# Logits of a second attention layer in pairs of 64-row tiles over three banks, with the tail pieces of each batch moved

### Which function is being tuned?

```python
qkv = x @ qkv_w.T + qkv_b                      # x: layernorm(h), (8, 164, 256)
q, k, v = ...                                  # (8, 16 heads, 164, 16) each
logits = einsum('bhqd,bhkd->bhqk', q, k) / 4
logits = logits - softplus(decay_alpha)[:, None, None] * abs(pos_q - pos_k)
attn = softmax(logits, axis=-1)
out = einsum('bhqk,bhkd->bhqd', attn, v)
h = h + (out.transpose(0, 2, 1, 3).reshape(8, 164, 256) @ out_w.T + out_b)
```

### What was edited?

A half's 128 feature rows are now two groups of 64 rows, of four heads each. A unit is a half, a tile of 82 queries, a group and two heads: 16 units for each batch instead of 12. Its logits are a product over 64 rows in the row tile at 0 or 64, and the two units of a pair, one for each group, are issued one after the other, into different ones of the banks 4, 5 and 2. The masked keys hold four copies of each half instead of eight, made by one operation for the batch. The ring has 8 buffers of two heads instead of 4 of three, and a unit's probabilities are turned four units after its logits instead of two. Queries move from bank 2 to bank 0, the row sums from bank 2 to bank 3. The pieces of the neighbouring batches stand at other units in the programs of TensorE, ScalarE and VectorE, and the values of a batch are computed within its own units instead of the batch before's. In TensorE's program the pieces stood at units 0 (turn4), 2 (router), 3 (mix1 of b-1), 4 (turn1), 5 (sums1), 6 (keys1), 7 and 8 (project_out1), 9 (queries1), 10 (mix1 of b) and 11 (values1 of b+1) of 12; they now stand at the pairs that begin with unit 2 (turn4, values1 of b), 4 (mix1 of b-1, router), 6 (turn1), 8 (sums1), 10 (keys1), 12 (queries1, project_out1) and 14 (mix1 of b) of 16.

```diff
-        kb = [ednf[:, i * KC * HH * T:(i + 1) * KC * HH * T].rearrange("p (c h t) -> p c h t", c=KC, h=HH) for i in range(2)]
+        kb = [ednf[:, i * KC * GH * T:(i + 1) * KC * GH * T].rearrange("p (c k t) -> p c k t", c=KC, k=GH) for i in range(2)]
+        ring = [ednf[:, FFC * GN + i * 2 * T:FFC * GN + (i + 1) * 2 * T].rearrange("p (k t) -> p k t", k=2) for i in range(8)]
...
-        UNITS1 = [(half, t, n, min(3, HH - n)) for half in range(KC) for t in range(NT) for n in range(0, HH, 3)]
+        UNITS1 = [(half, t, g, n) for half in range(KC) for t in range(NT) for n in range(0, GH, 2) for g in range(2)]
         NU1 = len(UNITS1)
+        RING = 8
+        LAG = 4
+        LOGITS = [(4, 5, 2)[u % 3] for u in range(NU1 - 1)] + [5]
+        FREED = [u - max([w for w in range(u) if LOGITS[w] == LOGITS[u]] or [w - NU1 for w in range(NU1) if LOGITS[w] == LOGITS[u]]) - 1 for u in range(NU1)]
...
             def logits1(b, p, u):
-                half, t, n, w = UNITS1[u]
+                half, t, g, n = UNITS1[u]
+                rows = slice(64 * g, 64 * g + 64)
                 if u == 0:
                     pe.wait_ge(s_q1, 2 * b + 2)
-                if u % (NU1 // 2) == 0:
-                    pe.wait_ge(s_kb, 2 * b + half + 1)
-                since(pe, s_min, NU1 * b + u - 1)
-                mm(bank[4 + u % 2][0:TT, 0:w * T], q1[p][:, half, t * TT:(t + 1) * TT], kb[p][:, half, n:n + w, :],
-                   start=True, stop=True).then_inc(s_sps, 1)
+                    pe.wait_ge(s_kb, b + 1)
+                since(pe, s_min, NU1 * b + u - FREED[u])
+                mm(bank[LOGITS[u]][0:TT, 0:2 * T], q1[p][rows, half, t * TT:(t + 1) * TT], kb[p][rows, half, n:n + 2, :],
+                   start=True, stop=True, tile_position=(64 * g, 0)).then_inc(s_sps, 1)
...
             def step1(b, p, first=False, second=False, final=False):
-                for u in range(NU1):
-                    logits1(b, p, u)
+                for u in range(0, NU1, 2):
+                    logits1(b, p, u)
+                    logits1(b, p, u + 1)
...
             def probs_turned(b, u):
-                nc.scalar.copy(pT[half][0:TT, :, n:n + w, t * TT:(t + 1) * TT],
-                               bank[6 + u % 2][0:TT, 0:NT * w * TT].rearrange("p (k h q) -> p k h q", k=NT, h=w)).then_inc(s_pt[1], 1)
+                nc.scalar.copy(pT[half][0:TT, :, GH * g + n:GH * g + n + 2, t * TT:(t + 1) * TT],
+                               bank[6 + u % 2][0:TT, 0:NT * 2 * TT].rearrange("p (k h q) -> p k h q", k=NT, h=2)).then_inc(s_pt[1], 1)
...
             def least(b, u):
-                since(dve, s_ptps, NU1 * b + u - 3)
+                since(dve, s_ptps, NU1 * b + u - RING + 1)
...
-                for half in range(KC if b else 0):
-                    g.tensor_tensor(kb[p][:, half, :, :], ksb1[:, half:half + 1, :].to_broadcast([P, HH, T]),
-                                    hmask[:, :].unsqueeze(2).to_broadcast([P, HH, T]), ALU.mult).then_inc(s_kb, 1)
+                if b > 0:
+                    g.tensor_tensor(kb[p], ksb1.unsqueeze(2).to_broadcast([P, KC, GH, T]),
+                                    gmask[:, :].unsqueeze(1).unsqueeze(3).to_broadcast([P, KC, GH, T]), ALU.mult).then_inc(s_kb, 1)
```

More of the change, by code:

```diff
@@ L13 @@
 HH = HEADS // KC
+GH = HH // 2
 PC = 6
@@ L76, in early_fusion_kernel @@
         hmask = sb("hmask", [P, HH])
+        gmask = sb("gmask", [P, HH // 2])
         cmask = sb("cmask", [TT, 2, CH], i32)
@@ L221, in early_fusion_kernel @@
         pT = [carve(NT, HH, T) for i in range(2)]
-        ring = [carve(3, T) for i in range(4)]
         q1 = [carve(KC, T) for i in range(2)]
@@ L368, in _ @@
                 sp.dma_start(rawdown[n], a["edn"][:, n, :, :]).then_inc(s_down, 16)
-            for dst, src in ((arow, "alpha"), (b1c, "b1"), (b2c, "b2")):
+            for dst, src in ((arow, "alpha"), (b1c, "b1"), (b2c, "b2"), (gmask, "gmask")):
                 sp.dma_start(dst[:, :], a[src]).then_inc(s_l1c, 16)
@@ L711, in _ @@
             pe.wait_ge(s_w1in, 64)
-            pe.wait_ge(s_l1c, 16 * 7)
+            pe.wait_ge(s_l1c, 16 * 8)
             def turn1(b):
@@ L732, in queries1 @@
             def queries1(b):
-                since(pe, s_rbs, b - 1)
+                pe.wait_ge(s_k1, b + 1)
                 for o in range(KC):
@@ L736, in queries1 @@
                         for i, (kw, kx) in enumerate(PRODUCTS):
-                            last = mm(bank[2][:, o * T:(o + 1) * T], wqp[:, c, o * P:(o + 1) * P, kw], xnTp[:, kx, c, :],
+                            last = mm(bank[0][:, o * T:(o + 1) * T], wqp[:, c, o * P:(o + 1) * P, kw], xnTp[:, kx, c, :],
                                       start=(c == 0 and i == 0), stop=(c == KC - 1 and i == 2))
@@ L765, in turn_probs @@
                 for kt in range(NT):
-                    for i in range(w):
-                        last = nc.tensor.transpose(bank[6 + u % 2][0:TT, (kt * w + i) * TT:(kt * w + i + 1) * TT],
-                                                   ring[u % 4][0:TT, i, kt * TT:(kt + 1) * TT], ident[0:TT, 0:TT])
+                    for j in range(2):
+                        last = nc.tensor.transpose(bank[6 + u % 2][0:TT, (kt * 2 + j) * TT:(kt * 2 + j + 1) * TT],
+                                                   ring[u % RING][0:TT, j, kt * TT:(kt + 1) * TT], ident[0:TT, 0:TT])
                 last.then_inc(s_ptps, 1)
@@ L800, in mix1, with sums1 @@
                 last.then_inc(s_pv1, 1)
-            def sums1(b):
+            def sums1(b, final=False):
                 pe.wait_ge(s_rspread, b + 1)
+                pe.wait_ge(s_v1, b + 1 if final else b + 2)
                 for half in range(KC):
                     for t in range(NT):
-                        last = mm(bank[2][:, half * T + t * TT:half * T + (t + 1) * TT],
+                        last = mm(bank[3][:, half * T + t * TT:half * T + (t + 1) * TT],
                                   rspread[0:TT, t, half * P:(half + 1) * P],
@@ L822, in step1 @@
             def step1(b, p, first=False, second=False, final=False):
-                for u in range(NU1):
+                for u in range(0, NU1, 2):
                     logits1(b, p, u)
-                    if first and u == 1:
+                    logits1(b, p, u + 1)
+                    if first and u == 0:
                         shared_down(GR - 1)
                         pe.wait_ge(s_hsh, 2 * GR)
[L829 to L834, removed]
-                            turn4(b - 2)
-                        elif u == 2:
-                            router(b - 2)
[L838 to L843, removed]
+                    for w in (u - LAG, u + 1 - LAG):
+                        if w >= 0:
+                            turn_probs(b, w)
+                        elif not first:
+                            turn_probs(b - 1, NU1 + w)
+                    if u == 2:
+                        if not (first or second):
+                            turn4(b - 2)
+                        values1(b, 0)
+                        values1(b, 1)
+                    elif u == 4:
+                        if not first:
+                            mix1(b - 1, 1 - p, 1)
+                        if not (first or second):
+                            router(b - 2)
+                    elif u == 6 and not final:
+                        turn1(b + 1)
+                    elif u == 8 and not first:
+                        sums1(b - 1)
+                    elif u == 10 and not final:
+                        keys1(b + 1)
+                    elif u == 12:
+                        if not final:
+                            queries1(b + 1)
+                        if not first:
@@ L844, in step1 @@
                             project_out1(b - 1, 0)
-                        elif u == 8:
                             project_out1(b - 1, 1)
[L847 to L856, removed]
@@ L857, in step1 @@
-                    if u == 10:
+                    elif u == 14:
                         if first:
@@ L887, in ff_up @@
                 last.then_inc(s_fups, 1)
-            turn_probs(B - 1, NU1 - 2)
+            turn_probs(B - 1, NU1 - 4)
+            turn_probs(B - 1, NU1 - 3)
             pe.wait_ge(s_min, NU1 * B - 1)
             ff_up(0)
+            turn_probs(B - 1, NU1 - 2)
             turn_probs(B - 1, NU1 - 1)
@@ L895, in _ @@
             mix1(B - 1, 1, 1)
-            sums1(B - 1)
+            sums1(B - 1, final=True)
             router(B - 2)
@@ L1200, in keys1 @@
                 act.wait_ge(s_k1ps, b + 1)
-                since(act, s_kb, 2 * b)
+                since(act, s_kb, b)
                 for o in range(KC):
@@ L1218, in probs @@
                 act.wait_ge(s_min, NU1 * b + u + 1)
-                for i in range(w):
-                    col = t * HEADS + half * HH + n + i
-                    ins = acte(ring[u % 4][0:TT, i, :], ring[u % 4][0:TT, i, :], ACT.Exp, scale=-1.0,
+                for j in range(2):
```

(65 more changed lines are left out.)

20 lines of the change are left out of this document (9 added, 11 removed).

### What did one profiled run look like?

The page is one execution under the profiler, slowest core; times in us unless marked ns, Lnnn a source line. Parts: engine busy times, 40 slices in busy tenths (PEclk is TensorE's granted clock), DMA queues, the critical chain, the costliest instruction groups (busy, mean ns, idle before and its releaser), DMA issues.

```text
span 653.4 us, 13696 instructions
## 1 busy us (share of the span) xinstructions
PE 578.5 (89%) x4320; PEld 383.5 (59%) x4321; DVE 408.1 (62%) x1259; ACT 322.9 (49%) x991; POOL 292.4 (45%) x249
## 2 busy tenths in 40 slices
PE   6588899899897757899999988999999999987997
PEld 4444455556545534677676665666666666665775
DVE  0356866777644884445453466777877877757853
ACT  2354255455422252233332227787787788757630
POOL 4056735655500063984250697676576634101100
PEclk9768899999997888999999979999999999999999
DMA  7550000000019113222321100010110100000002
GB/s 233 146 200 3 21 2 22 22 21 21 2 42 388 73 40 142 70 80 73 77 50 49 49 19 8 26 36 2 36 36 3 34 8 3 12 12 11 1 23 63
DMA packets 20384, 35.20 MB, mean 54 GB/s; under 512 B 4022, under 2 KB 14760, under 8 KB 19486
## 3 DMA queue, kind: packets, MB, share of 16 engines
q1 hardware_dynamic: 14764, 19.40, 9.2%
q0 software_dynamic: 2880, 6.82, 4.0%
q10 hardware_dynamic: 2692, 8.37, 3.5%
HBM read 25.41 MB, written 6.36 MB: 49 GB/s over the span
## 4 chain that ended last, share of the span: by engine, by line
PE 60%; DVE 18%; issue 6%; ACT 4%; DMA 2%; POOL 1%; DVEq 1%; ACTq 0%; SPq 0%; POOLq 0%
PE bank L758 7%; PE bank L647 7%; PE bank L482 5%; PE bank L918 4%; PE bank L664 4%; PE bank L592 3%; PE bank L885 3%; PE bank L767 3%; ACT eup L1221 2%; PE bank L506 2%; DVE eup L1678 2%; PE bank L817 2%; DVE eup L1580 2%; PE bank L796 2%; PE bank L602 2%
## 5 line engine op out<-in xcount | busy, mean ns | idle before, releaser
L1221 ACT ACTIVATE eup<-eup,mn 82x164 f32<-82x164 f32 x256 | 107.7, 423 | 45.9 <-DVE mn L1678 45.5
L1678 DVE CUSTOM_DVE_ANT_0 eup<-bank,qb 82x164 f32<-82x164 f32 x256 | 70.6, 320 | 31.2 <-PE bank L758 29.0
L758 PE MATMUL bank<-edn,eup 128*82 128x492 f32 (+1 forms) x192 | 87.4, 538 | 0.9 <-DVE h L1575 0.8
L767 PEld LDWEIGHTS bank<-ident,eup 82*82 82x82 f32 x512 | 43.7, 119 | 52.7 <-issue 35.7
L482 PE MATMUL bank<-qb,eup 128*82 128x328 f32 (+1 forms) x192 | 71.5, 480 | 1.2 <-DVE eup L1392 0.7
L647 PE MATMUL bank<-eup,tiles 128*128 x336 | 60.5, 331 | 0.6 <-issue 0.6
L767 PE MATMUL bank<-ident,eup 82*82 82x82 f32 x512 | 52.4, 235 | 4.4 <-ACT eup L1221 3.0
L2002 POOL TENSOR_TENSOR edn<-eup,hmask 128x1312 f32<-128x1312 f32 x14 | 33.0, 2377 | 47.2 <-ACT eup L1203 47.2
L1872 POOL TENSOR_TENSOR eup<-eup 128x82 f32<-128x82 f32 (+3 forms) x32 | 18.1, 595 | 74.9 <-DVE eup L1363 74.9
L1392 DVE COPY_PREDICATED eup<-cmask,bank 41x328 f32<-41x328 int32 x64 | 33.9, 541 | 23.2 <-PE bank L482 21.1
L1221 ACT ACTIVATION_READ_ACCUMULATOR eup<-eup,mn 82x1 f32 x256 | 48.2, 188 | 0.0
(11 more groups left out here) (262 smaller groups left out, 1274.1 us busy)
## 6 DMA issues: line engine op xcount, KB each, us to landing
eup<-in_eup ACTq DMA_DIRECT2D x4, 1536.0 KB, 11.6
routed_out<-tiles SPq DMA_DIRECT2D x28, 128.0 KB, 1.7
x2T<-x2Ts SPq DMA_DIRECT2D x15, 164.0 KB, 2.3
eup<-in_w SPq DMA_DIRECT2D x2, 1024.0 KB, 5.9
eup<-in_edn SPq DMA_DIRECT2D x2, 768.0 KB, 9.9
tiles<-in_edn SPq DMA_DIRECT2D x2, 768.0 KB, 13.5
rows_in<-x2s SPq DMA_DIRECT2D x8, 160.0 KB
out<-h SPq DMA_DIRECT2D x8, 160.0 KB
```

What stands on the lines that cost most here:

```text
L758: mm(bank[4 + u % 2][0:TT, 0:w * T], q1[p][:, half, t * TT:(t + 1) * TT], kb[p][:, half, n:n + w, :], start=True, stop=True).then_inc(s_sp ...
L767: last = nc.tensor.transpose(bank[6 + u % 2][0:TT, (kt * w + i) * TT:(kt * w + i + 1) * TT], ring[u % 4][0:TT, i, kt * TT:(kt + 1) * TT], ...
L1221: ins = acte(ring[u % 4][0:TT, i, :], ring[u % 4][0:TT, i, :], ACT.Exp, scale=-1.0, bias=mn[:, col:col + 1], accum_out=rsum[p][:, col:col ...
L1678: ins = v.tensor_tensor_reduce(out=ring[u % 4][0:TT, i, :], in0=bank[4 + u % 2][0:TT, i * T:(i + 1) * T], in1=fade[t][:, half * HH + n + i ...
```

### What were the times without the change?

| what | value |
| --- | --- |
| median of 3 runs (lowest, highest) | 652.66 us (651.71, 653.96) |
| the profiled execution: its own time, its span | 655.19 us, 653.4 us |
| busy share of the span: PE, DVE, ACT, POOL | 89%, 62%, 49%, 45% |
| first and last logits of the second attention (PE, L758) | 384.5 us, 577.1 us |
| chain that ended last: PE, DVE, issue, ACT | 60%, 18%, 6%, 4% |
| largest line of that chain | PE bank L758, 7% |
| steady part, 430 to 527 us: ACT L1221 (exponential) waited for DVE L1678 (minimum) | 20.6 us, 20 times |
| the same part: DVE L1678 waited for PE L758 (logits) | 10.6 us, 17 times |
| the same part: PE L767 (turning) waited for ACT L1221 | 0.9 us, 4 times |

### What was predicted before the run?

TensorE was taken to bound the second attention; with the overlap, three level engines plus waits gave a 21.2 us period, 3.1 less. Eight batches save 25 us, the drain takes back 1: 652.7 - 24 = 629 us, range 619 to 643.

### Faster or slower?

New time over old: 1.088, so slower.

| kernel | median us | lowest, highest (runs) | ratio to the kernel before (95%) |
| --- | --- | --- | --- |
| before | 653.31 | 651.71, 654.49 (4) | |
| after | 711.29 | 709.50, 844.74 (4) | 1.088 (1.084 to 1.092) |

The changed kernel is 8.8% slower; 629 us were predicted. The 844.74 us are a single run with a mean clock of 0.636, which the ratio leaves out; the other three lie within 2.5 us.

A forecast was written before the change was run, and what follows sets the result against it.

The forecast's parts named there:

- TensorE sets the pace of the stage: Second attention, steady part: TensorE is busy 23.36 us of a 24.3 us batch, VectorE 19.20 and ScalarE 18.91.
- Two row tiles overlap and save 4.3 us of streaming a batch: Logits' products on TensorE: if row tiles overlap as column tiles do, TensorE loses 4.3 us a batch, to about 19.2.
- The durations of the rows hold after the change: Second attention: the sum used durations read before the change, such as 0.27 us of logits streaming for a head's 164 columns.
- its strongest way to the other side: Logits on TensorE: row tiles do not overlap, four more units add about 0.5 us a batch, 657 us; slower given 0.07.
- The deeper ring and the longer lag help, and waits cost 1.5 to 2 us a batch: Second attention: both help, but a pair needs the unit two before it read, leaving 1.5 to 2 us of waits.
- Three engines level near 19.4 us: Second attention: TensorE about 19.2 us a batch, VectorE and ScalarE 19.2 to 19.5, so none can hide the others' waits.
- GpSimd's halved masking is off the path: Masking of the keys on GpSimd: halved by the change, but said to lie off the path that sets the time.

### Why was the prediction wrong?

The measured time is 8.8% above the kernel before; 629 us, 3.6% below it, were predicted. The main cause: the logits' products over 64 rows instead of 128 let TensorE's granted clock fall, from 1.00 to 0.80 in the attention stage, and while it is at the lower of its two levels TensorE's work takes nearly twice as long: a unit of three heads over 64 rows took 1.93 us there and 1.05 at the full clock. With the changed kernel's pairs run one after another, 64 rows against 128 rows was 735.2 us against 683.9, with the clock at 0.77 against 0.99. In the kernel before, with nothing else touched, 64-row products took it from 656.1 to 709.4 us (the four runs from 692.7 to 724.3), with TensorE busy 99% of a stretch of 180 us and the clock at 0.77. There the clock also fell after 58 us without any idle time of TensorE. Whether the number of rows or the row-tile mode does it stays open.

In order, from the kernel before, by the ratios of these runs on its 656 us: the new order, banks and lag with products over all 128 rows, +26 us (1.040); 64 rows instead of 128, +52 us (1.119); the overlap of the two row tiles, -20 us (1.088). The sum is +58 us, the measured loss.

- **TensorE sets the pace of the stage.** Right for the kernel before, where it was busy 96% of the stretch. It does not set it alone: with half the columns in each logits product, 4.3 us of streaming less a batch, a batch in the last part of the stage took 22.0 us instead of 24.4, a saving of 2.4.
- **Two row tiles overlap and save 4.3 us of streaming a batch.** Right as a mechanism: a pair took 0.79 us, against 1.26 with full rows. The Trainium skill says in "TensorEngine Tiling (Array Packing)", section "Key Properties", that different tiles can run matmuls in parallel, and the trace agrees: a pair took 0.79 us where one unit of the same kernel, alone, took 0.78. As a term it was mis-sized: 0.47 us for each of eight pairs is 3.8 us a batch at the full clock, and in time the overlap gave 20 to 24 us in all, not 34.
- **The durations of the rows hold after the change.** This is the step that failed. Every duration in the sum was read at a granted clock of 1.00, and the sum took that clock as a constant. It fell to 0.80, and TensorE, put at 19.2 us a batch, was busy 26.9 us in each (134.41 us over five). The prediction named no path by which it could fall; its strongest way to the other side was row tiles that do not overlap, with 657 us. With float16 products over all 128 rows added to the changed kernel, an estimated 4.4 us a batch at the full clock, the clock went back to 1.00 and the time from 711 to 690 us. The Trainium skill says in "TensorE: Matmul & The Clock Gate", Part 1, that a gate sets the clock by how busy the engine has been, with two states, 1.2 and 2.4 GHz. The two levels agree with the trace. That busy share, as the profile counts it, does not foretell the clock here: it was 99% at 0.77 with 64-row products and 88% at 0.99 with full rows. Rows are not all of it either: in the kernel before with half the columns and all 128 rows the clock was 0.89 from 400 to 450 us, and a fall there stood behind idle time of TensorE. In the changed kernel the fall at 452 us stood behind idle time too, yet its order with full rows held 0.99 with as much of it.
- **The deeper ring and the longer lag help, and waits cost 1.5 to 2 us a batch.** The size is about right for the order of the kernel before: there, with half the columns, about 1.9 of the 4.3 us went to waits. For the new order it failed in sign. At the full clock, with full rows, TensorE had about the work of the kernel before (24.3 us busy a batch against 23.6), yet a batch took 27.6 us and not 24.4. The ring and the lag were not run alone. The lag of four units was longer on paper only: before a unit is turned, ScalarE must have copied the one two before it, and that copy stood in its program behind the exponentials of the unit just ahead of the current pair. Moving the copies one step earlier brought 684 to 672 us. The copies' place in ScalarE's program stood in the kernel, and the prediction did not trace it.
- **Three engines level near 19.4 us.** Not level, and TensorE is the reason. VectorE was busy 17.8 us a batch and ScalarE 19.9 (89.10 and 99.40 us over five), near the 19.2 to 19.5 that were forecast, but TensorE was busy 26.9. Their shares of the stage fell, since a batch took 30.2 us and they waited for TensorE.
- **GpSimd's halved masking is off the path.** Right: it was busy less (74 us of 180 instead of 97), and no engine is listed as waiting for its masking.

### What carries over to other kernels?

A saving on TensorE is worth its rows only if the clock at which they were read survives the change: before counting a 64-row product or an overlap as time saved, run the old kernel with the smaller product alone and look at the granted clock of the stage. A high busy share of TensorE is no assurance. A lag between producers and consumers is as long as the tightest engine's program makes it, so follow the copy that frees the bank through each engine's order, not only the distance between the units.

### What did the runs show of the hardware?

With 64-row float32 products in a stream that kept TensorE busy 177.57 of 180 us, the granted clock was 0.77, alternating between 1.0 and 0.5 (from 440 to 446 us it was 0.50 with PE busy 6.00 of 6.00 us, and it fell at 547 us after 58 us without idle time). The same stream with 128-row products held 1.00. Extra float16 products over 128 rows, two for each unit, held it at 1.00 again beside the 64-row ones. Rows are not all of it: with 128 rows and half the columns the clock was 0.89 over 50 us of the stage. Two row tiles of 64 rows in different banks ran four records of 328 columns in 0.79 us at the full clock, where two records alone in the array took 0.78 in the same kernel. A 64-row unit took 0.06 us longer at the full clock than a 128-row one: 0.78 against 0.72 us for two heads, 1.05 against 0.99 for three.
